# Exponentials of all node-pair cosines made during the sort, loaded per cell group, with 12 ranking rounds moved along

**Trace summary.** The page is one execution under the profiler, slowest core; times in us unless marked ns, Lnnn a source line. Parts: engine busy times, 40 slices in busy tenths (PEclk is TensorE's granted clock), DMA queues, the critical chain, the costliest instruction groups (busy, mean ns, idle before and its releaser), DMA issues.

```text
span 6779.4 us, 160488 instructions
## 1 busy us (share of the span) xinstructions
PE 4668.5 (69%) x39560; PEld 4045.1 (60%) x39561; DVE 4038.9 (60%) x12037; ACT 2638.9 (39%) x8748; POOL 4287.6 (63%) x4442
## 2 busy tenths in 40 slices
PE   2116989989966555556333333488888878888887
PEld 1116888878855555555333333377777767777776
DVE  7996555555555555553222222377777757777776
ACT  0005777777733333333000000144444434444443
POOL 0003656666667777772777777577777757777774
PEclk9756676575655555556555555555555555555555
DMA  3000000000012222223111111311111121111112
GB/s 124 0 0 13 21 21 21 22 21 21 21 36 41 40 41 40 40 40 50 26 26 26 26 26 26 25 26 26 26 26 26 26 23 26 26 26 26 26 26 22
DMA packets 245242, 195.85 MB, mean 29 GB/s; under 512 B 117815, under 2 KB 180463, under 8 KB 245162
## 3 DMA queue, kind: packets, MB, share of 16 engines
q0 software_dynamic: 141632, 134.12, 13.2%
q1 hardware_dynamic: 103530, 60.73, 3.3%
HBM read 152.12 MB, written 42.43 MB: 29 GB/s over the span
## 4 chain that ended last, share of the span: by engine, by line
PE 33%; POOL 26%; issue 22%; DVE 9%; DMA 9%; ACT 1%; POOLq 0%; ACTq 0%; DVEq 0%; SPq 0%
POOL xg L499 26%; PE PS L753 9%; DMA xg<-conv_nodes,gidx 6%; PE PS L652 4%; PE PS L735 3%; PE PS L745 2%; PE PS L643 2%; PE PS L737 2%; PE PS L736 2%; DVE qT_all L1292 2%; DVE qT_all L1293 2%; DMA xg<-relation_nodes,gidx 2%; PE PS L633 1%; PE PS L675 1%; PE PS L857 1%
## 5 line engine op out<-in xcount | busy, mean ns | idle before, releaser
L499 POOL DMA_INDIRECT xg<-conv_nodes,gidx x1808 | 1727.3, 955 | 653.0 <-issue 477.9
L482 POOL DMA_INDIRECT edges_by_destination<-row,slot_i x810 | 816.4, 1008 | 1097.4 <-ACT slot_i L920 882.7
L499 POOL DMA_INDIRECT xg<-relation_nodes,gidx x904 | 853.9, 945 | 389.5 <-issue 262.0
L499 POOL DMA_INDIRECT xg<-source_part,gidx x904 | 883.9, 978 | 293.6 <-issue 272.1
L857 PE MATMUL PS<-xg,sort_b 128*128 128x64 f32 x1808 | 441.2, 426 | 706.0 <-DMA xg<-relation_nodes,gidx 692.2
L652 PE MATMUL PS<-xg,sort_b 128*128 128x66 f32 x3616 | 879.8, 425 | 7.1 <-DVE sort_b L1674 3.5
L857 PEld LDWEIGHTS PS<-xg,sort_b 128*128 128x128 f32 x1808 | 402.4, 327 | 746.2 <-issue 680.9
L652 PEld LDWEIGHTS PS<-xg,sort_b 128*128 128x128 f32 x3616 | 809.8, 329 | 53.5 <-issue 43.6
L987 ACT ACTIVATE gidx<-sort_a 128x4 int32 (+1 forms) x678 | 140.5, 208 | 1572.7 <-PE PS L857 1100.6
L753 PE MATMUL PS<-qT_all,xg 128*128 x3024 | 639.4, 381 | 72.3 <-issue 68.6
L1592 DVE TENSOR_TENSOR OUT<-OUT,PS 128x65 f32 (+1 forms) x452 | 100.4, 222 | 956.7 <-PE PS L857 861.5
(11 more groups left out here) (316 smaller groups left out, 10625.4 us busy)
## 6 DMA issues: line engine op xcount, KB each, us to landing
xg<-conv_nodes,gidx POOLq DMA_INDIRECT x1808
edges_by_destination<-feat SPq DMA_DIRECT2D x1, 16872.0 KB, 52.1
rows<-edges_by_destination SPq DMA_DIRECT2D x226, 74.0 KB
xg<-source_part,gidx POOLq DMA_INDIRECT x904
xg<-relation_nodes,gidx POOLq DMA_INDIRECT x904
edges_by_destination<-row,slot_i POOLq DMA_INDIRECT x810
attr_in<-in_attr_dram SPq DMA_DIRECT2D x162, 79.4 KB
relation_nodes<-big SPq DMA_DIRECT2D x25, 256.0 KB, 4.1
```

Of the source, the lines that this page charges most:

```text
L482: pool.indirect_dma_start(out=t_edge1[:, :], in_=row1[:, j, c * RF:(c + 1) * RF], in_offset=None, out_offset=bass.IndirectOffsetOnAxis(ap= ...
L499: pool.indirect_dma_start(out=xg[:, g.ring, j, cols], out_offset=None, in_=table[:, :], in_offset=bass.IndirectOffsetOnAxis(ap=gidx[:, g.r ...
```

**Starting point.**

| what | value |
|---|---|
| time, median of 3 runs | 6,780.03 us (6,776.93 to 6,789.18) |
| the profiled execution's own time | 6,781.29 us |
| its span in the trace | 6,779.4 us |
| granted TensorE clock, mean | 0.56 of full speed |
| sort, 340 to 510 us: VectorE / TensorE / ScalarE busy | 164.0 / 29.3 / 0.0 us of 170 |
| cells, 1190 to 1360 us: TensorE / VectorE / ScalarE / GpSimd busy | 162.5 / 97.4 / 126.1 / 103.1 us of 170 |
| cells, 1190 to 1360 us: granted clock, DMA share, rate | 0.58, 0.08, 21 GB/s |
| a 256 KB store of a table later in the kernel, issue to landing | 4.1 us (median of 25) |

**Computes.**

```python
# layer 0: attention by the cosine of the two nodes of an edge
Hn = H / jnp.maximum(norm, EPS)
scores = jnp.sum(Hn[row] * Hn[col], axis=1)
m = jax.ops.segment_max(scores, row, num_segments=num_nodes)
e = jnp.exp(scores - m[row])
s = jax.ops.segment_sum(e, row, num_segments=num_nodes)
attn = e / s[row]
out = jax.ops.segment_sum(attn[:, None] * H[col], row, num_segments=num_nodes)
...
x = _layernorm(x + _L0_gnn_ref(x, src, dst, 3125), axis=-1)
x = _layernorm(x + _L1_gnn_ref(...), axis=-1)   # edge MLP, sum at dst, GRU
x = _layernorm(x + _L2_gnn_ref(...), axis=-1)   # relational conv
x = _layernorm(x + _L3_gnn_ref(...), axis=-1)   # two transformer convs
```

**Patch.** All 25x25 blocks of exponentials are made once, in 125 chunks of 128x640, and stored in a DRAM table of 41 MB (the first scratch table becomes larger). TensorE and ScalarE make 24 chunks before the first turn of the sort and the others behind every second turn, through a ring of three staging tiles. In the cell loop each group loads its four 128x128 f32 blocks from the table into a ring of seven tiles; the cosine matmuls and the exponentials leave the loop. 12 of the 54 ranking rounds, with their packing and scatter, move into the sort, so 42 rounds run beside the cells and the last 12 rounds of groups have none beside them.

```diff
-R0 = 2
+R0 = -(-(NPAD * NPAD) // NSLOT)
...
+RANK_BESIDE = (1, 5, *range(8, 18))
+EARLY = len(RANK_BESIDE)
+FIRST_PACK = 9
+CELL_ROUNDS = NBLK // NSC - EARLY
+BLOCKS = 5
+CHUNK = BLOCKS * P
+CHUNKS = NT * NT // BLOCKS
+STAGE = 3
+EXPO_RING = CELL_ROUND
+CHUNKS_BESIDE = [24, 8, 0, 8, 0, 8, 0, 9, 0, 9, 0, 10, 0, 11, 0, 11, 0, 11, 0, 11, 0, 5, 0]
...
+        stage = sort_a[:, 3 * EC:3 * EC + STAGE * CHUNK].rearrange("p (n s) -> p n s", n=STAGE)
+        expo = big[:, 0:EXPO_RING * S].rearrange("p (n s) -> p n s", n=EXPO_RING)
+        off_source = big[:, EXPO_RING * S:(EXPO_RING + 1) * S].bitcast(bf16).rearrange("p (n s) -> p n s", n=2)
+        cellw = xg_all[:, 0:2 * S].rearrange("p (n s) -> p n s", n=2)
...
+        def expo_slot(g):
+            return (g.slot % CELL_UNROLL) % EXPO_RING, \
+                g.sweeps * 2 + (g.slot // CELL_UNROLL * 2 + g.slot % CELL_UNROLL // EXPO_RING)
+        def cell_sweep(e, step, beside, rounds):
             U = CELL_UNROLL
-            def peeled(t):
+            def peeled(t, with_rounds):
                 step(lambda off: Group(t + off, (t + off) % U, (t + off) // U) if 0 <= t + off < NC else None)
-                if beside and 0 <= t < NC:
+                if with_rounds and 0 <= t < NC:
                     beside(t // CELL_ROUND, t % CELL_ROUND)
+            def loop(first, end, with_rounds):
+                with e.Fori(first, end) as q:
+                    for c in range(U):
+                        step(lambda off: Group(q * U + (c + off), c + off, q))
+                        if with_rounds:
+                            beside(q * 2 + c // CELL_ROUND, c % CELL_ROUND)
             for t in range(-2, U):
-                peeled(t)
-            with e.Fori(1, NC // U - 1) as q:
-                for c in range(U):
-                    step(lambda off: Group(q * U + (c + off), (c + off) % U, q))
-                    if beside:
-                        beside(q * 2 + c // CELL_ROUND, c % CELL_ROUND)
+                peeled(t, True)
+            loop(1, rounds // 2, True)
+            for t in range(rounds // 2 * U, (rounds // 2 + 1) * U):
+                peeled(t, True)
+            loop(rounds // 2 + 1, NC // U - 1, False)
             for t in range((NC // U - 1) * U, NC + 3):
-                peeled(t)
+                peeled(t, False)
...
+        def chunk(n):
+            return n // BLOCKS, slice(n % BLOCKS * CHUNK, (n % BLOCKS + 1) * CHUNK)
+        def chunks_beside(turn):
+            done_before = sum(CHUNKS_BESIDE[:turn])
+            return range(done_before, done_before + CHUNKS_BESIDE[turn])
...
+            def load_attr(q, j, last):
+                if not (isinstance(q, int) and q == 0):
+                    sp.wait_ge(s_pack, q * NSC + (j + 1 - NSC))
+                cols = ds((q * NSC + j) * (CB * FE), CB * FE)
+                sp.dma_start(attr_in[0:EP - 1, j, :], at_v[:, cols]).then_inc(s_at[j], 16)
+                if last:
+                    sp.dma_start(attr_in[EP - 1:EP, j, :], at_last[:, cols]).then_inc(s_last[j], 16)
+                else:
+                    sp.sem_inc(s_last[j], 16)
+            def store_chunk(n):
+                a, cols = chunk(n)
+                sp.wait_ge(s_exp, n + 1)
+                sp.dma_start(expo_rows[tile(a), cols], stage[:, n % STAGE, :]).then_inc(s_stored[n % STAGE], 16)
+            expo_rows = t_edge0.rearrange("a b -> (a b)")[0:NPAD * NPAD].rearrange("(d s) -> d s", s=NPAD)
+            for j in range(NSC):
+                load_attr(0, j, True)
+            r = 0
+            for turn in range(len(CHUNKS_BESIDE)):
+                for n in chunks_beside(turn):
+                    store_chunk(n)
+                    if turn == 0 and n == FIRST_PACK:
+                        r += 1
+                        for j in range(NSC):
+                            load_attr(r, j, True)
+                if turn == 0 or (turn % 2 == 1 and r < EARLY - 1):
+                    r += 1
+                    for j in range(NSC):
+                        load_attr(r, j, True)
+            assert r == EARLY - 1
+            for i in range(STAGE):
+                sp.wait_ge(s_stored[i], 16 * len(range(i, CHUNKS, STAGE)))
+            sp.wait_ge(s_code, 1)
+            def load_expo(g, slot):
+                v = nc.values_load_multi_w_load_instructions(
+                    code[0:1, ds(g.k * CODE, CODE)], engines=[mybir.EngineType.SP], min_val=0, max_val=(NT - 1) * P,
+                    skip_runtime_bounds_check_because="the codes are clamped to the last block when they are written")[1]
+                wait_done(sp, Cells.weights, g, back=EXPO_RING)
+                for j in range(G):
+                    sp.dma_start(expo[:, slot, tile(j)], expo_rows[ds(v[j], P), ds(v[G], P)])\
+                        .then_inc(s_expo[slot], 16)
+            def cell_round(r, attr, last):
+                for c in range(CELL_ROUND):
+                    load_expo(Group(r * CELL_ROUND + c, c, 0), c)
+                    if attr and c in (1, 3, 5):
+                        load_attr(r + EARLY - 1, c // 2, last)
+            cell_round(0, False, False)
+            with sp.Fori(1, LAST_ROUNDS - EARLY + 1) as q:
+                cell_round(q, True, True)
+            with sp.Fori(LAST_ROUNDS - EARLY + 1, CELL_ROUNDS + 1) as q:
+                cell_round(q, True, False)
+            with sp.Fori(CELL_ROUNDS + 1, NC // CELL_ROUND) as q:
+                cell_round(q, False, False)
...
+            def cosines(n):
+                a, cols = chunk(n)
+                if n >= 2:
+                    pe.wait_ge(s_exp, n - 1)
+                o = banks(4 + 2 * (n % 2), 2)
+                for c0, c1 in ((0, 512), (512, CHUNK)):
+                    for k, (weight, source) in enumerate(((t_hm, t_hh), (t_hm, t_mm), (t_lh, t_hl))):
+                        last = mm(o[:, c0:c1], weight[:, tile(a)], source[:, cols.start + c0:cols.start + c1],
+                                  start=(k == 0), stop=(k == 2))
+                last.then_inc(s_dots, 1)
+            pe.wait_ge(s_tab[1], 25)
+            for n in chunks_beside(0):
+                cosines(n)
+            for i, turn in enumerate(turns):
                 for h in range(turn.parts):
                     pe.wait_ge(s_part, turn.before + h + 1)
                     for k in range(4):
                         last = tr(banks(h)[:, tile(k)], keys[turn.at][:, tile(4 * h + k)], ident[:, :])
                     last.then_inc(s_flip, 1)
+                if i % 2 == 1 and i < len(CHUNKS_BESIDE):
+                    for n in chunks_beside(i):
+                        cosines(n)
...
-            def dots(g, at_s, at_d):
-                wait_done(pe, Cells.exps, g, back=2)
-                pe.nop(nofuse=True)
-                for j in range(G):
-                    o = banks(g.par)[:, tile(j)]
-                    d = ds(at_d[j], P)
-                    mm(o, t_hm[:, d], t_hh[:, ds(at_s, P)], start=True, stop=False)
-                    mm(o, t_hm[:, d], t_mm[:, ds(at_s, P)], start=False, stop=False)
-                    last = mm(o, t_lh[:, d], t_hl[:, ds(at_s, P)], start=False, stop=True)
-                last.then_inc(Cells.dots.sem, 1)
...
-                    v = cell_values(at(1))
-                    dots(at(1), v[G], v[0:G])
...
-            def exponentials(g):
-                wait_done(act, Cells.dots, g)
-                wait_done(act, Cells.weights, g, back=2)
-                A(expo[:, g.par, :], banks(g.par), ACT.Exp).then_inc(Cells.exps.sem, 1)
+            def exponentials(n):
+                act.wait_ge(s_dots, n + 1)
+                if n >= STAGE:
+                    act.wait_ge(s_stored[n % STAGE], 16 * (n // STAGE))
+                A(stage[:, n % STAGE, :], banks(4 + 2 * (n % 2), 2)[:, 0:CHUNK], ACT.Exp).then_inc(s_exp, 1)
+            r = 0
+            for turn in range(len(CHUNKS_BESIDE)):
+                for n in chunks_beside(turn):
+                    exponentials(n)
+                    if turn == 0 and n == FIRST_PACK:
+                        for j in range(NSC):
+                            pack(r, j)
+                        r += 1
+                if turn == 0 or (turn % 2 == 1 and r < EARLY):
+                    for j in range(NSC):
+                        pack(r, j)
+                    r += 1
+            assert r == EARLY
...
-                if c in (1, 3, 5) and not (isinstance(r, int) and r == 0):
-                    pack(r - 1, c // 2)
-            cell_sweep(act, cell_step, beside)
-            for j in range(NSC):
-                pack(NBLK // NSC - 1, j)
-            def copy_pairs(dst_, width, on_pe, copied, func=ACT.Copy, first=4, **kw):
+                if c in (1, 3, 5) and not (isinstance(r, int) and (r == 0 or r > CELL_ROUNDS)):
+                    pack(r + EARLY - 1, c // 2)
+            cell_sweep(act, cell_step, beside, CELL_ROUNDS)
...
+            def rank_beside(r, k):
+                if not (isinstance(r, int) and r >= CELL_ROUNDS):
```

(121 more changed lines are left out.)

**Forecast.** The prediction took VectorE to bound the sort and TensorE the cell loop, with GpSimd's scatters next after the change. It summed 6,780 - 264 + 62 - 10 = 6,568 us and predicted 6,570 us, range 6,470 to 6,690 us.

**Effect.** About level: a run takes 0.24% more time than it did.

The changed kernel takes 6,801.30 us (median of 20 runs, 6,788.10 to 6,813.33) against 6,782.25 us of the kernel before (20 runs). The ratio is 1.0024, 95% interval 1.0018 to 1.0031: a quarter of a per cent slower, about 16 us by the ratio (the medians differ by 19 us). The 264 us that the cell loop was to give back did not come. The profiled execution's own time is 6,806.2 us, its span 6,804.4 us.

A forecast was written before the change was run, and what follows sets the result against it.

The forecast's parts named there:

- The 264 us that the cell loop was to give back: Cell loop: forecast to shrink from about 1,339 us to some 1,075 us, 264 us less.
- TensorE set the pace of the loop, and a group without cosines takes it 2.6 us: Cell loop: removing twelve cosine matmuls, 1.32 us of a 3.88 us period, leaves TensorE about 2.6 us a group.
- GpSimd comes next, 19.0 us a round of 15 scatters: Cell loop, rounds with scatters: each costs 1.00 us plus about 0.26 us issue, so 15 take 19.0 us a round.
- the forecast's two terms, 798 and 218 us: Cell loop: 42 rounds at 19.0 us are 798 us; the last 12, without scatters, at 7 x 2.6 us are 218 us.
- 60 us for coupling and for the new loads: Cell loop: 60 us added for coupling and four 64 KB loads a group, 28 issues a round at 0.23 us or more.
- The strongest way to the other side: loads that don't overlap, 4.1 us a group: Cell loop: a group takes a 256 KB transfer's 4.1 us; loop 1,550 us, kernel about 7,050 us; chance of slower 0.08.
- Twelve ranking rounds in the sort cost 50 us: Sort: a ranking round costs VectorE 4.2 us; twelve are 50 us, all on the path.
- 12 us for transposes behind the cosines: Sort: 125 blocks of cosines and exponentials run beside VectorE; 12 us allowed for transposes queued behind them.
- 10 us back after the loop, for packing that isn't left over: After the cell loop: no packing is left over, which gives 10 us back.

**Why the prediction was wrong.**

The main cause: SyncE's instruction stream sets the pace of the changed cell loop. Each of the four loads of a group costs SyncE 0.566 us from one issue to the next (a 333 ns issue, 86 ns of register work, a 29 ns move and the gaps), and the read of the group's addresses 0.76 us with its register work. With the attribute loads a round of seven groups takes SyncE 24.2 us, while a round of the kernel before took 24.8 us with the cosines in it. The loop fell from 1,343.5 to 1,300.0 us only; it alone accounts for 225 of the 233 us by which the forecast was short. With one load a group of as many 512-byte pieces (from other columns of the table, so that the first layer's weights were wrong) it took 1,011 us and the kernel 6,515.5 us (ratio 0.9599); with a quarter of the bytes and the same number of loads (first-layer weights wrong again) it took 1,285 us; with the group's one address read split into three shorter ones and nothing else changed it took 1,637 us and the kernel 7,128.7 us (ratio 1.0513).

- *TensorE set the pace of the loop, and a group without cosines takes it 2.6 us.* Right in kind, too dear in size. The 1.32 us of cosines were taken off one group that lasted 3.88 us, while the mean group lasted 3.54 us; that would have left 2.2 us. In the kernel with one load a group the rounds without scatters took 15 us, 2.1 us a group, with TensorE busy throughout at a granted clock of 0.50.
- *GpSimd comes next, 19.0 us a round of 15 scatters.* Right as a bound, but not the next one met. With the loads' issue made cheap, rounds took about 20 us and the loop 1,011 us; the forecast's two terms, 798 and 218 us, make 1,016. That they agree is luck, as their errors cancel: a round with scatters was up to 1 us longer than forecast, one without 3 us shorter.
- *60 us for coupling and for the new loads.* This is the step that failed. It priced an issue at 0.23 us, the duration of an attribute load's issue instruction alone, as "28 issues a round", and never added up SyncE's whole list. The issue of a load of exponentials took 333 ns, and the instructions and gaps around it another 233 ns; the address reads were left out. 28 x 0.566 + 7 x 0.76 us is 21.2 us, and with the attribute loads the round was 24.2 us, above GpSimd's 19.0 us. The term was 284 us (1,300 less 1,016), not 60.
- *The strongest way to the other side: loads that don't overlap, 4.1 us a group.* The right stage and the wrong cause. The loads overlap: in the kernel with one load a group each load of 256 KB took 5.4 us to land (median), and yet a group took 2.1 to 2.9 us. What runs one after another is SyncE's issue of them, 3.1 us a group with the address read.
- *Twelve ranking rounds in the sort cost 50 us.* Close: with six of them the loop began 27.6 us earlier, so 4.6 us each, 55 us for twelve. This is all of the 54.9 us by which the loop starts later. *12 us for transposes behind the cosines*: nothing of it is seen; the 125 chunks cost VectorE's path no measurable time.
- *10 us back after the loop, for packing that isn't left over.* 2.7 us, from 42.2 to 39.5 us between the sums and the next gather.

So the change pays 54.9 us in the sort and takes 43.5 us out of the loop and 2.7 us behind it. This leaves 8.7 us. The two profiled executions differ by 25 us; 9.8 us of the rest lie in the making of the relation tables (125.3 against 115.5 us, at a granted clock of 0.55 against 0.63), whose work the change doesn't touch. This came back: a second profile of the changed kernel (with an address read asked for twice in its source, of which the trace has one) shows 125.0 us there, at 0.55 again, while four kernels that differ from it only in the first layer and the sort took 113.6 to 113.9 us at 0.62 to 0.66. Why the clock is lower there in the changed kernel isn't shown. The last 6.5 us stay open too. That second timing gave a ratio of 1.0007 (0.9997 to 1.0017) against 1.0024 (1.0018 to 1.0031), so the loss lies between nothing and 0.3%.

That the move of ranking rounds is worth nothing by itself fits the cause: a round returned to the loop made it 4.9 us longer, since its attribute loads go on SyncE's list again, and one moved to the sort costs VectorE 4.6 us. With six rounds moved instead of twelve the ratio was 1.0016 (1.0006 to 1.0026).

The Trainium skill says in "DMA: Bandwidth & Descriptors", section "Issuing engines are not separate DMA queues", that the sequencer's time to initiate a DMA "is usually small relative to the DMA itself". For a single load the trace agrees in part: 0.566 us of SyncE's time against 2.1 us to landing, in the kernel with three address reads, is about a quarter. It is four such loads and an address read in each group, 3.0 us and all from one engine, and the attribute loads on top, that turn the small number into the bound: GpSimd's scatters would have allowed a group in 2.9 us (20 us a round with one load a group).

**What to carry to other kernels.**

When work is replaced by loads, add up the whole instruction stream of the engine that issues them, per round, like that of a compute engine: issues with the register work around them, address reads, and the loads that it issued already. That engine isn't in the table of busy times, so its load must be looked up line by line; a consumer that waits for loads which are allowed to run far ahead is the sign. Fewer and larger issues are then worth more than fewer bytes.

**What the hardware showed that had not been expected.**

- An issue of a load on SyncE took 333 ns for 128 pieces of 512 B, 333 ns for 128 pieces of 128 B, and 377 ns for 512 pieces of 512 B (medians; the last with one address from a register instead of two): its time hardly depends on what it moves. Single issues took up to 1.9 us, of the last kind up to 2.5 us.
- SyncE's read of eight values from SBUF took 0.52 to 0.75 us (median 0.53), of two about 0.47 us, of one 0.27 us (medians).
- Without the cosine matmuls the granted clock in the loop was 0.50 throughout, the 1.2 GHz level, with TensorE busy 66% of the time (111.5 of 170 us), and also where it was busy without a break (100 of 100 us, in the kernel with one load a group). In the kernel before it had been 0.58 to 0.72 in stretches of 170 us of the loop with TensorE busy 89% or more. What sets the level isn't shown.
